# Eight-core graph layer: h made per tile, bias put into opened PSUM banks, last block in column halves

**Profile.** How to read it: one execution, slowest core, us unless ns; L and a number is a source line. 1 busy time by engine, 2 the same in 40 slices (tenths; PEclk the granted TensorE clock), 3 DMA queues, 4 the chain that set the end, 5 groups by cost and what they waited for, 6 DMA issues and landing times.

```text
span 85.9 us, 1629 instructions; the slowest of 8 cores (84.5 to 85.9 us)
## 1 busy us (share of the span) xinstructions
PE 71.2 (83%) x416; PEld 36.2 (42%) x416; DVE 60.2 (70%) x115; ACT 60.5 (70%) x83; POOL 44.7 (52%) x103
## 2 busy tenths in 40 slices
PE   1996599973999999999999999899999689992100
PEld 0332354421555555555555555355555234451100
DVE  3037999999797979999797979364641095588640
ACT  1520977499999999999998956999940799333300
POOL 4616475765323223569898897989950000543500
PEclk9999999999999999999999999999999999999955
DMA  0898999999999999999999700000000000003151
GB/s 0 176 248 241 318 263 283 327 311 335 354 315 351 318 309 372 326 337 332 336 325 179 98 6 0 0 0 4 4 4 8 4 0 8 0 0 122 45 211 38
DMA packets 5717, 14.83 MB, mean 173 GB/s; under 512 B 708, under 2 KB 1860, under 8 KB 5572
## 3 DMA queue, kind: packets, MB, share of 16 engines
q1 hardware_dynamic: 5556, 14.44, 55.3%
q10 hardware_dynamic: 144, 0.21, 1.0%
HBM read 13.80 MB, written 0.85 MB: 171 GB/s over the span
## 4 chain that ended last, share of the span: by engine, by line
PE 24%; DMA 24%; POOL 17%; SPq 17%; issue 6%; ACT 4%; DVE 4%; POOLq 0%; DVEq 0%; ACTq 0%
DMA w_raw<-w 24%; SPq L232 9%; SPq L236 7%; PE psum L518 5%; POOL w_lo L294 5%; PE psum L522 5%; PE psum L519 5%; PE psum L553 3%; POOL w_hi L291 3%; POOL w_raw L288 3%; PE psum L558 3%; PE psum L554 3%; POOL rstd L280 3%; ACT h_hi L354 1%; POOL nmr L283 1%
## 5 line engine op out<-in xcount | busy, mean ns | idle before, releaser
L518 PE MATMUL psum<-a_hi,h_hi 128*128 128x416 f16 x104 | 35.2, 339 | 3.7 <-ACT h_hi L354 1.9
L519 PE MATMUL psum<-a_lo,h_hi 128*128 128x416 f16 x104 | 35.2, 339 | 0.0
L522 PE MATMUL psum<-a_hi,h_lo 128*128 128x416 f16 x104 | 20.7, 339 | 0.4 <-DVE h_lo L430 0.4
L342 ACT ACTIVATE psum<-x,nmr,rstd 128x512 f32<-128x512 f32 x25 | 18.5, 770 | 2.8 <-POOL nmr L283 2.6
L397 DVE BATCH_NORM_STATS2 bn<-x 128x6 f32<-128x512 f32 x26 | 16.8, 683 | 3.7 <-DMA x<-x_own 3.5
L430 DVE TENSOR_TENSOR h_lo<-psum,h_hi 128x1024 f16<-128x1024 f32 (+1 forms) x14 | 15.5, 1110 | 4.9 <-ACT h_hi L354 4.9
L276 POOL TENSOR_SCALAR var_eps<-mv 128x2 f32<-128x2 f32 (+1 forms) x18 | 3.8, 212 | 27.5 <-DVE mv L403 14.2
L518 PEld LDWEIGHTS psum<-a_hi,h_hi 128*128 128x128 f16 x104 | 10.1, 97 | 14.4 <-issue 7.1
L410 DVE SCALAR_TENSOR_TENSOR a_lo<-adjT,a_hi 128x832 f16<-128x832 f32 (+1 forms) x15 | 13.6, 904 | 3.3 <-ACT a_hi L363 3.2
L363 ACT ACTIVATE a_hi<-adjT 128x832 f16<-128x832 f32 (+1 forms) x15 | 11.9, 794 | 3.5 <-DMA adjT<-adjT_own 3.5
L354 ACT ACTIVATE h_hi<-psum 128x1024 f16<-128x1024 f32 (+1 forms) x14 | 13.1, 933 | 1.3
(11 more groups left out here) (55 smaller groups left out, 54.4 us busy)
## 6 DMA issues: line engine op xcount, KB each, us to landing
x<-x_own SPq DMA_DIRECT2D x11, 512.0 KB, 15.5
adjT<-adjT_own SPq DMA_DIRECT2D x11, 416.0 KB, 17.8
w_raw<-w SPq DMA_DIRECT2D x1, 1024.0 KB, 20.4
x<-x_own SPq DMA_DIRECT2D x3, 256.0 KB, 5.9
out<-rows_out SPq DMA_DIRECT2D x3, 256.0 KB, 2.2
adjT<-adjT_own SPq DMA_DIRECT2D x3, 208.0 KB, 6.6
x<-x_own SPq DMA_DIRECT2D x2, 128.0 KB, 3.9
bias<-b SPq DMA_DIRECT2D x1, 256.0 KB, 20.2
```

The costliest lines, as they stand in the source:

```text
L342: nc.scalar.activation(h32[t % H_RING], x[:, t, :], ACT.Relu, bias=nmr[:, t:t + 1], scale=rstd[:, t:t + 1]).then_inc(h_made, 1)
L518: nc.tensor.matmul(g_acc[c], hi, a_hi[:, t % RING, :], start=(t == 0), stop=False)
L519: nc.tensor.matmul(g_acc[c], hi, a_lo[:, t % RING, :], start=False, stop=False)
L522: return nc.tensor.matmul(g_acc[c], h_lo[:, t % RING, c * P:(c + 1) * P], a_hi[:, t % RING, :], start=False, stop=(t == T - 1))
```

**Starting point.**

| what | before |
|---|---|
| timed runs | 86.64, 88.25, 88.27 us; median 88.25 us |
| profiled execution, span of the slowest core | 85.9 us |
| spans of the eight cores | 84.5 to 85.9 us |
| median span and granted clock, cores 0 to 3 | 85.3 us, 0.974 |
| median span and granted clock, cores 4 to 7 | 85.2 us, 0.978 |
| busy, share of the span | PE 83%, DVE 70%, ACT 70%, POOL 52% |
| first product of the tiles / last one ended | 9.62 us / 68.0 us |

**Reference program.**

```python
h = maximum(layernorm(x), 0.0)                 # x: 3327 x 512, f32
x = x + (adj @ (h @ weight) + bias)            # adj: 3327 x 3327, weight: 512 x 512
h = maximum(layernorm(x), 0.0)
x = x + attention_layer(h, adj, pairs, Wq, bq, Wk, bk)   # mask is adj == 1
```

**Modification.**

- Mean, variance, scale, h and its high and low parts are made for each tile instead of each step of two; adj keeps its steps. x is loaded singly for eight tiles.
- Counts of ones: nine tiles of adj singly between tiles, 12 and 5 tiles after g is split. Before: 16 tiles between steps, 10 after.
- The bias is loaded after all of x and adj, and the weight after the bias. POOL adds x + bias after tiles 15, 18 and 21. The weight's high part is made by ACT after tiles 19 to 22, its low part by DVE after the last tile.
- TensorE opens four PSUM banks with products of zeros; ACT writes 32·(x + bias) there, and the weight products accumulate onto it. The separate addition on DVE, and POOL's additions of epsilon and negation of the mean, are gone for the three full blocks: epsilon is a third entry given to the variance aggregation.
- Order of the blocks: 0, the short one, 1, 2; block 2 is made in two halves of columns in two banks and stored in two parts from two queues.

```diff
-LOADS, LOAD_OF = spans([1] * 4 + [2] * 11)
-STEPS, STEP_OF = spans([1] * 4 + [2] * 11)
+X_LOADS, X_LOAD_OF = spans([1] * 8 + [2] * 9)
+A_LOADS, A_LOAD_OF = spans([1] * 4 + [2] * 11)
+A_STEPS, A_STEP_OF = spans([1] * 4 + [2] * 11)
-COUNTS = {4: (0, 2), 5: (2, 2), 6: (4, 2), 8: (6, 2), 9: (8, 2), 10: (10, 2), 12: (12, 2), 13: (14, 2)}
-LATE_COUNTS = [(16, 10)]
+COUNTS = {9: (0, 1), 11: (1, 1), 13: (2, 1), 15: (3, 1), 17: (4, 1), 18: (5, 1), 23: (6, 1), 24: (7, 1), 25: (8, 1)}
+LATE_COUNTS = [(9, 12), (21, 5)]
+WEIGHT_STEPS = [19, 20, 21, 22]
+BIAS_STEPS = [15, 18, 21]
-WARM_UP = 16
+WARM_UP = 12
 # loads
+            for g, (t, n) in enumerate(A_LOADS):
+                while loaded < len(X_LOADS) and X_LOADS[loaded][0] <= t + n - 1 + LEAD:
+                    load_x(loaded)
+                    loaded += 1
+                if g > 0:
+                    load_adj(g)
             sp.dma_start(bias[:], dram["b0"].rearrange("(a d) -> a d", a=1).broadcast_to([P, D])
                          ).then_inc(bias_in, 16)
+            sp.dma_start(w_raw[:], dram["w0"]).then_inc(w_in, 16)
 # POOL, tiles
+            for t in range(T):
+                of = slice(t, t + 1)
+                pool.wait_ge(var_done, t + 1)
+                nc.gpsimd.tensor_scalar(var_eps[:, of], mv[:, t, 1:2], EPS, H_SCALE ** -2, ALU.add, ALU.mult
+                                        ).then_inc(eps_added, 1)
+                pool.wait_ge(eps_added, t + 1)
+                nc.gpsimd.tensor_tensor(rstd[:, of], var_eps[:, of], minus_half[:], ALU.pow).then_inc(rstd_done, 1)
+                if t > 0:
+                    pool.wait_ge(rstd_done, t + 1)
+                    nc.gpsimd.tensor_scalar(nmr[:, of], mv[:, t, 0:1], rstd[:, of], -1.0, ALU.mult, ALU.mult
+                                            ).then_inc(stat_done, 1)
+                if t in BIAS_STEPS:
+                    b = BIAS_STEPS.index(t)
+                    pool.wait_ge(bias_in, 16)
+                    nc.gpsimd.tensor_tensor(x1[:, b, :], x[:, b, :], bias[:], ALU.add).then_inc(bias_added, 1)
 # ACT, tiles
+            for t in range(1, T):
+                if A_STEPS[A_STEP_OF[t]][0] == t:
+                    adj_high(A_STEP_OF[t])
+                make_h(t)
+                h_high(t)
+                if t in COUNTS:
+                    count_ones(act, COUNTS[t])
+                if t in WEIGHT_STEPS:
+                    k = WEIGHT_STEPS.index(t)
+                    act.wait_ge(w_in, 16)
+                    nc.scalar.activation(w_hi[:, k, :], w_raw[:, k, :], ACT.Copy, scale=W_SCALE).then_inc(w_hi_made, 1)
 # ACT, rows
+            for b in (2, 0, 1):
+                for cols, product in products[b]:
+                    act.wait_ge(bias_added, b + 1)
+                    act.wait_ge(banks_opened, 2 if b == 2 else b + 3)
+                    ins = nc.scalar.activation(product, x1[:, b, cols], ACT.Copy, scale=PRODUCT_SCALE)
+                ins.then_inc(seeded[b], 1)
             for c in range(C):
                 act.wait_ge(g_done, c + 1)
                 nc.scalar.activation(g_hi[:, c, :], g_acc[c], ACT.Copy,
                                      scale=G_SCALE / (ADJ_SCALE * H_SCALE)).then_inc(g_hi_made, 1)
+            count_ones(act, LATE_COUNTS[0])
+            rectified(0)
+            count_ones(act, LATE_COUNTS[1])
+            rectified(1)
+            rectified(2)
+            store_block(act, 2, HALF_COLS[1], 2)
 # TensorE
+            def open_bank(k):
+                nc.tensor.matmul(psum[:, C + k, :], zeros[:, 0:P], zeros[:], start=True, stop=False
+                                 ).then_inc(banks_opened, 1)
 # DVE, rows
-            def add_product(b):
-                linked(nc.vector.scalar_tensor_tensor(out=x1[:, b, :], in0=product(b), scalar=1.0 / (G_SCALE * W_SCALE),
-                                                      in1=x1[:, b, :], op0=ALU.mult, op1=ALU.add))
+            for k in range(C):
+                dve.wait_ge(w_hi_made, k + 1)
+                nc.vector.scalar_tensor_tensor(out=w_lo[:, k, :], in0=w_raw[:, k, :], scalar=W_SCALE, in1=w_hi[:, k, :],
+                                               op0=ALU.mult, op1=ALU.subtract).then_inc(w_lo_made, 1)
```

More of the change, by code:

```diff
@@ L76, in gnn_kernel @@
         psum = ctx.enter_context(nc.psum_tensor("psum", [P, 8, BANK], F32))
-        own["h2_acc"] = [psum[:, bank, :] for bank in (2, 3, C)]
+        own["products"] = [[(slice(0, D), psum[:, C, :])], [(slice(0, D), psum[:, C + 1, :])],
+                           [(slice(0, HALF), psum[:, C + 2, 0:HALF]), (slice(HALF, D), psum[:, C + 3, 0:HALF])]]
         stored = [ctx.enter_context(nc.semaphore(f"stored{b}")) for b in range(len(BLOCKS))]
@@ L91, in gnn_kernel @@
                 for b in range(len(BLOCKS)):
[L92 to L95, removed]
+                    engine.wait_ge(stored[b], STORE_COUNTS[b])
+            for b, parts in enumerate(own["products"]):
+                for cols, product in parts:
+                    ins = nc.vector.tensor_scalar(own["x1"][:, b, cols], product, 1.0 / PRODUCT_SCALE, None, ALU.mult)
+            ins.then_inc(x1_kept, 1)
             for engine in engines:
-                engine.wait_ge(h2_kept, 1)
+                engine.wait_ge(x1_kept, 1)
             for name in ("x1", "h2"):
@@ L170, in own_rows @@
         h32 = [psum[:, C + k, :] for k in range(H_RING)]
-        flag_acc = psum[0:1, 0, 0:1]
-        h2_acc = own["h2_acc"]
+        products = own["products"]
+        last_product = psum[:, 0, 0:PART_COLS]
+        spread_acc = psum[:, 1, 0:PARTS * 6 + 3]
+        flag_acc = psum[0:1, 2, 0:1]
         LAST = len(BLOCKS) - 1
-        HALF_COLS = [slice(0, D // 2), slice(D // 2, D)]
-        last_product = psum[:, C + LAST, 0:PART_COLS]
-        spread_acc = psum[:, 1, 0:PARTS * 6]
+        HALF_COLS = [slice(0, HALF), slice(HALF, D)]
         def part(q):
             return slice(q * PART_ROWS, (q + 1) * PART_ROWS), slice(q * PART_COLS, (q + 1) * PART_COLS)
[L182 to L186, removed]
+        x_in = [sem(f"x_in{g}") for g in range(len(X_LOADS))]
+        adj_in = [sem(f"adj_in{g}") for g in range(len(A_LOADS))]
         w_in = sem("w_in")
@@ L217, in own_rows @@
         bias_added = sem("bias_added")
-        product_done = sem("product_done")
+        last_bias_added = sem("last_bias_added")
+        seeded = [sem(f"seeded{b}") for b in range(LAST)]
+        product_done = [sem(f"product_done{b}") for b in range(len(BLOCKS))]
         link = sem("dve_link")
-        h2_made = sem("h2_made")
+        block_var = [sem(f"block_var{b}") for b in range(len(BLOCKS))]
+        block_rstd = [sem(f"block_rstd{b}") for b in range(len(BLOCKS))]
+        block_nmr = [sem(f"block_nmr{b}") for b in range(LAST)]
+        h2_made = [sem(f"h2_made{b}") for b in range(LAST)]
         rows_made = [sem(f"rows_made{b}") for b in range(len(BLOCKS))]
@@ L262, in sync_loads, with store_block @@
                     [PART_ROWS, PART_COLS])).then_inc(last_in, 16)
+        def store_block(engine, b, cols, after):
+            first, rows = BLOCKS[b]
+            engine.wait_ge(rows_made[b], after)
+            engine.dma_start(dram["out"][first:first + rows, cols], rows_out[0:rows, b, cols]).then_inc(stored[b], 16)
         def sync_stores(sp):
[L265 to L268, removed]
+            store_block(sp, 0, slice(0, D), 1)
+            first, rows = BLOCKS[LAST]
             sp.wait_ge(rows_made[LAST], 1)
@@ L312, in pool_tiles @@
             pool.wait_ge(last_in, 16 * 2 * PARTS)
-            nc.gpsimd.tensor_tensor(x1_last[:], x1_last[:], bias_last[:], ALU.add).then_inc(bias_added, 1)
+            nc.gpsimd.tensor_tensor(x1_last[:], x1_last[:], bias_last[:], ALU.add).then_inc(last_bias_added, 1)
         def pool_rows(pool):
[L316 to L321, removed]
@@ L326, in own_rows @@
+            block_scale(0)
+            block_bias(0)
+            block_scale(LAST)
+            for b in range(1, LAST):
+                block_scale(b)
+                block_bias(b)
         act_counts = [0]
@@ L337, in act_tiles, with ring_free @@
         def act_tiles(act):
[L338 to L353, removed]
-                nc.scalar.activation(h_hi[:, slot:slot + n, :], psum[:, bank:bank + n, :], ACT.Copy
-                                     ).then_inc(h_hi_made, 1)
+            def ring_free(last):
+                if last >= RING:
+                    act.wait_ge(tile_used, last - RING + 1)
             def adj_high(s):
-                t, n = STEPS[s]
-                ring_free(t, n)
-                for g in range(LOAD_OF[t], LOAD_OF[t + n - 1] + 1):
+                t, n = A_STEPS[s]
+                ring_free(t + n - 1)
+                for g in range(A_LOAD_OF[t], A_LOAD_OF[t + n - 1] + 1):
                     act.wait_ge(adj_in[g], 16)
@@ L364, in adj_high, with make_h, h_high @@
                                      scale=ADJ_SCALE).then_inc(a_hi_made, 1)
+            def make_h(t):
```

(187 more changed lines are left out.)

207 lines of the change are left out of this document (65 added, 142 removed).

**Outcome.** The edit cost 9.5% of the run time.

| | before | after |
|---|---|---|
| median of the timed runs | 87.59 us | 95.25 us |
| profiled execution, its own time | none on the page | 95.13 us |
| profiled execution, span of the slowest core | 85.9 us | 94.0 us |
| spans of the eight cores | 84.5 to 85.9 us | 91.1 to 94.0 us |
| last product of the tiles ended | 68.0 us | 75.3 us |

The ratio is 1.095, with an interval of 1.087 to 1.103: the changed kernel is slower. Of the 8.1 us by which the profiled spans differ, 7.3 lie ahead of the end of the tiles' last product and 0.8 behind it.

What follows compares the result with a forecast made beforehand. TensorE was taken to bound the tile stage, 312 matmuls or 55.1 us of 58.4. About 2.4 us gained behind the tiles, eaten by 2.6 us lost in them, gave 88.0 us, between 84.3 and 90.0.

Steps and rivals of the forecast that it cites:

- 2.6 us lost in the tiles: Tile stage: a new wait for the bias and ACT's pace behind it end TensorE at 70.6 us, 2.6 later than before.
- 2.4 gained behind them: Behind the tiles: a shorter block 2 chain (about 1.3 us) and end (about 2), against later counting, sum to about 2.4 gained.
- The chance for slower: Whole kernel: slower by over 2%, chance 0.20; within 2% and faster by over 2% had 0.40 each.
- this chain: Tile 16: POOL waits for the bias, then addition, scale and h make it ready at 46.8 us; TensorE wants it at about 45.
- at about 43 us: Landing of the bias behind all of x and adj, 12.6 MB, from added load rates; POOL is ready for it at about 37 us.
- Nine more tiles: ACT behind tile 16: 0.87 + 0.50 + 0.40 us per tile plus count or weight part, about 20.3 us, last h at 67.1.
- the way to slower: Last ten tiles: ACT's dependent pairs and single counts cost more than their pitches, TensorE starves, the time is 90.5 us.
- 0.177 us a matmul: TensorE in the tile stage: 312 matmuls at this pace are 55.1 us of the 58.4 the stage took before.
- The parts that were named: The end: block 2 loses DVE's 0.70 us addition and POOL's 0.20 and 0.19 us steps; short block leaves the end; halves hide work.
- the prediction's way to faster: Tile stage: the bias lands before ACT's lead is used up, the stage ends near 67 us and the time is 84.8 us.

**Why the prediction was wrong.**

**What was predicted.** 88.0 us, within 84.3 to 90.0, no clear change: 2.6 us lost in the tiles and 2.4 gained behind them. (These two add up to 0.2 more than the kernel before, so to 88.45 rather than 88.0.) Measured were 95.25 us against 87.59 of before, ratio 1.095 (1.087 to 1.103). The chance for slower was 0.20. In the profiled spans 7.3 us were lost up to the end of the tiles, and 0.8 were lost behind them: a miss of 4.7 and one of 3.2.

**The main cause.** GpSimd (POOL) makes the scale of each tile, and the change put into its order, after tile 15, an addition that needs the bias, whose load is issued behind all of x and adj. POOL stood 7.1 us for it; ScalarE (ACT), which needs POOL's scale, stood 6.9; TensorE stood 5.7 and then had one tile at the lower clock. With the load issued early and all else kept, the kernel took 89.65 us; with the load late and the additions five tiles later it took 90.06. The two edits took 5.6 and 5.2 of the 7.7 us away. Put alone into the kernel before, a wait for the late bias took it from 87.87 to 96.92 us. So the cause of the larger part is shown in both directions.

**The wait was named, its size was not.** The prediction had this chain: POOL waits in order after tile 15, ACT uses up its lead, TensorE stops at tile 16. The step that failed is the landing of the bias, "at about 43 us", read by adding up the rate of all loads until 12.6 MB had passed. It landed at 47.1. With what follows it, tile 16's high part was ready at 51.5 us instead of 46.8, and TensorE, which wanted it at 46.0 (the prediction had about 45), stopped for 5.7 us where about 1.8 were forecast. That is the whole miss of 4.7 in the tiles.

By the same sum the bytes of x, adj and bias were through at about 44.6 us in the changed kernel, and the completion came 2.5 later. The trace of the kernel before had this lag too: there the sum of x, adj, weight and bias, 13.7 MB, is reached at 47.4 us, and the bias landed at 49.8, 20.2 us behind its issue at 29.6. That row was there to be read; in the changed kernel it was 19.0 us behind an issue at 28.1.

**The pace behind the stall was right.** Nine more tiles were said to take ACT 20.3 us, by the pitches of its rows plus counts and weight parts. They took 20.0 (51.5 to 71.5 us). So the way to slower that the prediction named, ACT falling behind in the last ten tiles, isn't what happened: behind the slow tile TensorE waited for no high part of h.

**The clock was left out.** TensorE's granted clock went from the 2.4 GHz level to the 1.2 GHz level after the stop of 5 to 7.5 us on every core. The trace of the kernel before shows such a fall only at its end, from about 80 us, behind TensorE's last large products at 77.7, and the prediction took 0.177 us a matmul throughout. The Trainium skill, "TensorE: Matmul & The Clock Gate", section "What's actually happening", says that the throttled state is the default and activity releases it; with the stall filled by matmuls on zeros the clock did stay up on the six cores where at most 1.9 us of it were left, so the trace agrees. Yet that slow tile cost nothing in the time: with it gone the kernel took 95.50 us, because ACT's pace set the end of the tile stage.

**The end was said to gain 2.4 us and lost 0.8.** This is the second step that failed. The parts that were named did what was said: from block 2's last product to the last output written on chip it took 2.1 us less, and from there to the end 1.3 less. Two things that weren't named took more.

First the handover from the tiles to the rows. ACT's last count ended at 72.1 us, then came 1.6 us of nothing at the branch, 1.28 us of table load and 1.7 us of writing x + bias into the banks, before g could be split. VectorE (DVE), which now makes the weight's low part there, lost 2.25 us at the branch, and was done with that part at 77.06, just ahead of the first weight product at 77.41. In the kernel before, both had been idle for more than 3.6 us at that point, so the branch was hidden, and ACT had no banks to fill. (The table load was not hidden there; it stood ahead of g's split in both kernels.) TensorE's gap grew from 1.0 to 2.1 us.

Second, behind that gap the slowest core ran at the lower clock for 3.4 us. Up to block 1 it took 5.1 us where the seven cores whose clock stayed up took 3.5; by the end of block 2's products 1.4 us of this were left. The short block, now ahead of block 1, and its statistics take another 1.7: on a core with its clock up, the products of all blocks took 9.6 us against 7.9. Together 4.2 lost against 3.4 gained.

That the end was a miss of its own shows with the bias early: the prediction's way to faster had a tile stage that ends near 67 us give 84.8 us. It ended at 67.5 to 69.0 on the eight cores, and the kernel took 89.65.

The Trainium skill, "Runtime: NRT & Kernel Launch", section "Instruction fetch mechanics", says that a taken branch to code outside the window already fetched has to wait for the fetch. The idle time at the branch fits this, 1.6 us on ACT and 2.25 us on DVE; that it went into a fetch isn't shown. With the branch moved behind the rows those gaps were gone (87.74 us against 89.65), and two us came up again behind the last output. The Trainium skill, "ScalarE activation tables: per-element evaluation and per-set limits", section "Table sets in the compiler and the runtime", says that table loads are placed block by block; here one stood ahead of the first activation behind the branch, and was gone with the branch in both kernels.

**What stays open.** With the bias early and the branch moved behind the rows the changed kernel takes 87.74 us, ratio 1.011 (0.992 to 1.030): the rest of the change neither wins nor loses by what was measured. TensorE's first product of the tiles starts later in the profiled executions of the changed order, at 8.3 to 10.8 us on the eight cores with the bias early against 8.4 to 9.6 before; no run separates what that costs. Whether the kernel would win with the branch laid under a wait wasn't tried. Why the completion of the bias lags its bytes by some 2.5 us wasn't separated either.

**What to carry to other kernels.**

A wait in an engine's order stops all that stands behind it, also what has nothing to do with it. When a change moves work onto an in-order engine that feeds others, find when its last operand lands by the issue-to-landing row of that very load, not by a sum of bytes, and put the work behind that time: here five tiles later was enough. A branch costs nothing where its engine has slack. A table load can cost even there: in the kernel before ACT had idled 3.66 us, and its load began only when g was ready. A change that fills the slack gets the bill, so look at how long each engine idles at such a point before giving it more work there.

**What the runs showed of the hardware.**

- **The same idle time brings the clock down on some cores and not on others.** With the additions moved five tiles later TensorE waited 2.4 to 3.0 us for g on all eight cores; cores 2 and 4 fell to the lower level behind it, the others stayed up, core 3 with its 3.0 us among them. Here is core 4, which had waited 2.5 us (columns: window; length, busy us of PE, PEld, DVE, ACT, POOL with counts, clock, DMA share, GB/s), and below it core 1, which had waited 2.4 and did about twice the matmuls in the same stretch:
```profile
73.00:76.40 3.40, 3.40 (x31) 1.28 (x31) 0.89 (x3) 3.40 (x1) 0.00 (x0) 0.50 0.00 0
```
```profile
73.00:76.40 3.40, 3.40 (x60) 1.55 (x58) 1.71 (x5) 3.40 (x1) 0.55 (x1) 1.00 0.01 2
```
  Since the time is that of the slowest core, such a gap costs more than the mean core shows. In the changed kernel core 5 alone waited 2.1 us at this point, and alone fell; the others waited 0.9 to 1.6. It was the same ahead of the first tile there: cores 1, 5 and 6 had waited 2.3, 2.4 and 3.5 us for h and started at the lower level, core 3 had waited 3.3 and didn't.
- **Matmuls on zeros keep the clock up** (28 of them, 5.09 us) on the six cores whose rest of the stall was at most 1.9 us, at no price that can be told (95.50 us against 95.25).
- **A table load can stand behind a wait.** In the kernel before ACT idled 3.66 us for the first bank of g, and the load of 1.28 us began at 66.99 us, when that bank was ready, and not in the idle time. With the branch gone from there the load was gone too.
- **The load of the bias, one row of 2 KB read for each of 128 partitions, slows the stream about it.** The rate of all loads dipped where it stood: to 175 GB/s in slice 19 of the changed kernel, and with the early bias to 190 and 131 in slices 13 and 14 of its slowest core, from 295 and more beside them. With the early bias each of the eight cores moved 94 to 226 GB/s from 26 to 28 us and 106 to 186 from 28 to 30; in the kernel before, whose bias comes last, it was 309 to 357:
```profile
GB/s 1 192 173 234 299 298 347 339 340 304 335 295 190 131 323 365 338 341 330 334 311 336 160 0 0 7 0 0 7 4 15 7 7 0 0 11 107 36 129 119
```
